# Attention: shifts of v ahead of the next x, and c tiles between the y_low operations

## The edit

SyncE no longer waits for the whole of x at the head of a batch and no longer issues the next batch's x there. It issues the first three tiles' shifts first, with the loads of rows 2 and 3 between them, and the next x in four pieces after tiles 1 to 4. VectorE and ScalarE make c tiles 0 and 1 between the four y_low operations of the first half, c tiles 3 and 4 between those of the second, and tiles 2, 5, 6, 7 in the iterations 2, 4, 5, 6. GpSimd's taps run two tiles ahead instead of one. The semaphores of the stored rows start at one instead of zero. The diff is cut only by small parts.

```diff
--- before.py
+++ after.py
@@ -42,6 +42,9 @@
 EPS = 1e-5
 LEAD = 3
 
+C_Y = {0: 0, 4: 3}
+C_AT = {2: 2, 4: 5, 5: 6, 6: 7}
+
 
 FREE = 1
 SUMS = 8
@@ -52,6 +55,8 @@
           ("y", 1, 0): (6,), ("y", 1, 1): (7,), ("y", 1, 3): (8,), ("exp", 4): (9,), ("exp", 5): (10, 11),
           ("exp", 6): (12, 13), ("exp", 7): (14, 15)}
 NWQ = 4
+
+X_AT = (1, 2, 3, 4)
 LAG = 2
 TR_AT = 10
 
...
@@ -325,8 +330,12 @@
 
         @block.sync
         def _(sp):
-            def load_xT(b):
-                sp.dma_start(xT_raw[:], xT_view[b]).then_inc(raw_loaded, 16)
+            def load_xT(b, c):
+                t = slice(c * XC, (c + 1) * XC)
+                if c == 0:
+
+                    sp.wait_ge(xT_ready, b * NXC)
+                sp.dma_start(xT_raw[:, :, t], xT_view[b, :, :, t]).then_inc(raw_loaded, 16)
 
             def shift(src, dst, to, landed):
 
@@ -353,16 +362,15 @@
 
             def batch(b, last):
 
-                sp.wait_ge(xT_ready, (b + 1) * NXC)
-                if not last:
-                    load_xT(b + 1)
-                else:
-                    for r in STREAM_AT[0]:
-                        stream(r)
                 for i in range(LEAD):
                     shifts(b, i)
+                    if i + 2 < 4:
+                        load_rows(b, i + 2)
                 for it in range(NT):
-                    if last and it:
+                    if last and it == 0:
+
+                        sp.wait_ge(xT_ready, (b + 1) * NXC)
+                    if last:
                         for r in STREAM_AT.get(it, ()):
                             stream(r)
                     if it + LEAD < NT:
@@ -377,6 +385,8 @@
                             sp.dma_start(w1_raw[:, :, f], w1_view[:, :, f]).then_inc(w1_loaded[q], 16)
                     if it >= 3:
                         store(b, it - 3)
+                    if not last and it in X_AT:
+                        load_xT(b + 1, X_AT.index(it))
                 if last:
 
                     sp.wait_ge(score_full[(NT - 1) % 2], B * (NT // 2))
@@ -386,11 +396,11 @@
 
                     wait_full(sp, b, ("av", NT - 1))
                     load_w2(range(NWQ // 2, NWQ))
+                else:
+                    for i in range(2):
+                        load_rows(b + 1, i)
                 store(b, NT - 2)
                 store(b, NT - 1)
-                if not last:
-                    for i in range(4):
-                        load_rows(b + 1, i)
 
             def load_w2(pieces):
                 for q in pieces:
@@ -400,8 +410,8 @@
             def load_rows(b, i, first=False):
                 if not first:
 
-                    sp.wait_ge(x1_stored[i % 4], (b * 2 + i // 4) * 16)
-                sp.dma_start(rows[:, i % 4, :], x_view[b, i]).then_inc(rows_loaded[i % 4], 16)
+                    sp.wait_ge(x1_stored[i % 4], (b * 2 + i // 4) * 16 + FREE)
+                sp.dma_start(rows[:, i % 4, :], x_tiles[b * NT + i]).then_inc(rows_loaded[i % 4], 16)
 
             def store(b, i):
                 sp.wait_ge(x1_ready, b * NT + i + 1)
@@ -434,14 +444,14 @@
                 if c == 0:
                     for tile, src in CONSTS:
                         sp.dma_start(tile[:], src).then_inc(consts_loaded, 16)
-            for i in range(4):
+            for i in range(2):
                 load_rows(0, i, first=True)
 
             sp.wait_ge(consts_set, 3)
             batches(sp, batch)
             sp.wait_ge(consts_loaded, 16 * len(CONSTS))
             for s in x1_stored:
-                sp.wait_ge(s, B * 2 * 16)
+                sp.wait_ge(s, B * 2 * 16 + FREE)
 
         @block.tensor
         def _(pe):
@@ -577,7 +587,7 @@
                 if first:
                     act.wait_ge(first_loaded[c], 16)
                 elif c == 0:
-                    act.wait_ge(raw_loaded, b * 16)
+                    act.wait_ge(raw_loaded, b * NXC * 16)
                 t = slice(c * XC, (c + 1) * XC)
                 act.copy(xT_hi[:, :, t], xT_raw[:, :, t]).then_inc(xhi_done, 1)
 
@@ -589,8 +599,8 @@
                             wait_full(act, b, name)
                             act.activation(yT_hi[:, e, :], main_ps[main_use(name)[0]], ACT.Identity,
                                            bias=u_col[:, e:e + 1]).then_inc(yhi_done, 1)
-                            if it and e == 1:
-                                c_high(b, it - 1)
+                            if e % 2 == 0:
+                                c_high(b, C_Y[it] + e // 2)
                             if last:
                                 sum_abs(name)
                     if it >= 1:
@@ -604,8 +614,8 @@
                                    accum_out=row_sum[:, it:it + 1]).then_inc(probs_ready, 1)
                     if last:
                         sum_abs(("exp", it))
-                    if it != NT // 2 - 1:
-                        c_high(b, it)
+                    if it in C_AT:
+                        c_high(b, C_AT[it])
                 probs_hi(b, NT - 1)
                 scale_diag(b, NT - 1)
                 if last:
@@ -690,13 +700,14 @@
 
             def batch(b, last):
                 taps_of(b, 0)
+                taps_of(b, 1)
                 for it in range(NT):
                     if it >= 3:
                         inv_std(b, it - 3)
                     if it >= 1:
                         rest(b, it - 1)
-                    if it + 1 < NT:
-                        taps_of(b, it + 1)
+                    if it + 2 < NT:
+                        taps_of(b, it + 2)
                 inv_std(b, NT - 3)
                 rest(b, NT - 1)
                 inv_std(b, NT - 2)
@@ -777,6 +788,11 @@
                 dve.tensor_tensor(c_lo[:, i, :], c_sum[:, i % 2, :], c_hi[:, i, :], ALU.subtract).then_inc(
                     c_ready, 1)
 
+            def c_tile(b, it, e):
+
+                i = C_Y[it] + e // 2
+                (c_low if e % 2 else c_add)(b, i)
+
             def residual(b, i):
 
                 s, _ = main_use(("av", i))
@@ -804,11 +820,7 @@
                     if it % (NT // 2) == 0:
                         for e in range(KD):
                             y_low(b, it // (NT // 2), e)
-
-                            if it and e == 0:
-                                c_add(b, it - 1)
-                            if it and e == 2:
-                                c_low(b, it - 1)
+                            c_tile(b, it, e)
                     if it + LEAD < NT:
                         v_out(b, it + LEAD)
                     if it >= 1:
@@ -817,12 +829,12 @@
                     row_max(b, it)
                     if it >= 3:
                         normalize(b, it - 3)
-                    if it != NT // 2 - 1:
-                        c_add(b, it)
+                    if it in C_AT:
+                        c_add(b, C_AT[it])
                     if it >= 2:
                         residual(b, it - 2)
-                    if it != NT // 2 - 1:
-                        c_low(b, it)
+                    if it in C_AT:
+                        c_low(b, C_AT[it])
                 row_scales(b, NT - 1)
                 probs_low(b, NT - 1)
                 normalize(b, NT - 3)
@@ -864,7 +876,7 @@
                 dve.wait_ge(thr_step, 4)
 
             dve.memset(ones[:], 1.0).then_inc(ones_set, 1)
-            for n, s in enumerate((*main_taken, *tr_taken)):
+            for n, s in enumerate((*main_taken, *tr_taken, *x1_stored)):
                 dve.memset(free_cells[:, n:n + 1], 0.0).then_inc(s, FREE)
             dve.wait_ge(wv_hi_done, 1)
             dve.tensor_tensor(wv_lo, wv_raw[:], wv_hi, ALU.subtract).then_inc(wv_ready, 1)
```

More of the change, by code:

```diff
@@ L192, in build @@
         diag = sb(att, "diag", [NT])
-        free_cells = sb(att, "free_cells", [4])
+        free_cells = sb(att, "free_cells", [8])
         diag_junk = sb(att, "diag_junk", [P])
@@ L300, in attention @@
         xT_view = xT.rearrange("b (k p) s -> b p k s", p=P)
-        x_view = x.rearrange("b (t p) d -> b t p d", p=P)
+        x_tiles = x.rearrange("b (t p) d -> (b t) p d", p=P)
         x1_view = x1_dram.rearrange("(b t p) d -> b t p d", p=P, t=NT)
```

## What the kernel has to compute

```python
# attention layer, per batch (8 batches of 1024 rows, width 512)
qkv = x @ W_qkv + b_qkv;  q, k, v = split(qkv)
A = softmax(causal(q @ k.T / sqrt(512)))
C = w0 * v_prev + w1 * v + w2 * v_next      # v shifted by one row up and down
out = A @ C - diag(A)[:, None] * (w2 * v_next)
x = layernorm(x + out)
# feed-forward layer, weights rounded to -1, 0, 1 times a scale
h = gelu(x @ ternary(W1).T + b1)
x = layernorm(x + h @ ternary(W2).T + b2)
```

## The kernel as it stood

| what | value |
|---|---|
| median of 3 executions | 1820.54 us (1818.59 to 1821.45) |
| the profiled execution's own time | 1821.44 us |
| its span | 1819.6 us |
| TensorE matmul (PE) busy | 1759.3 us, 97% |
| VectorE (DVE) busy | 1315.2 us, 72% |
| GpSimd (POOL) busy | 592.3 us, 33% |
| ScalarE (ACT) busy | 483.9 us, 27% |
| DMA of the next x | 7 transfers, 2048 KB each, 10.3 us from issue to landing |
| DMA of a shift of v | 64 up and 64 down, 224 KB each, 2.5 us to landing |

### One profiled run, no edit

How to read it: one execution, slowest core, us unless ns; L and a number is a source line. 1 busy time by engine, 2 the same in 40 slices (tenths; PEclk the granted TensorE clock), 3 DMA queues, 4 the chain that set the end, 5 groups by cost and what they waited for, 6 DMA issues and landing times.

```text
span 1819.6 us, 23503 instructions
## 1 busy us (share of the span) xinstructions
PE 1759.3 (97%) x8034; PEld 1451.1 (80%) x8034; DVE 1315.2 (72%) x2351; ACT 483.9 (27%) x807; POOL 592.3 (33%) x583
## 2 busy tenths in 40 slices
PE   9998999999999998989999999999999999999998
PEld 6787877878787787878788888888888888888886
DVE  3796868678686867868987767776667766776664
ACT  2232323223232322345222222221222222222221
POOL 1555546364654636464211111111011110111110
PEclk9999999999999999999999999999999999999999
DMA  7215142422414242267301120111101121111201
GB/s 251 65 65 150 63 144 69 138 65 74 143 58 150 64 138 73 72 190 261 132 24 68 49 70 23 69 46 69 61 31 69 46 69 43 49 53 62 69 0 46
DMA packets 82526, 153.92 MB, mean 85 GB/s; under 512 B 11840, under 2 KB 14144, under 8 KB 81984
## 3 DMA queue, kind: packets, MB, share of 16 engines
q1 hardware_dynamic: 82496, 153.53, 25.9%
HBM read 86.39 MB, written 33.55 MB: 66 GB/s over the span
## 4 chain that ended last, share of the span: by engine, by line
PE 76%; DVE 16%; issue 3%; DMA 2%; ACT 1%; POOL 1%; SPq 1%; DVEq 0%; POOLq 0%
PE psum L451 26%; PE psum L976 24%; PE psum L990 24%; DVE c_sum L768 2%; DVE c_sum L772 1%; PE psum L486 1%; DVE rows L797 1%; DVE neg_max L763 1%; DMA v_prev<-zero_row 1%; DVE rows L785 1%; DVE c_lo L777 1%; PE psum L559 1%; DVE v L733 1%; DVE w2t L242 1%; DVE w_below L240 1%
## 5 line engine op out<-in xcount | busy, mean ns | idle before, releaser
L990 PE MATMUL psum<-w2t,hid_hi 128*128 128x512 f32 x1024 | 399.3, 390 | 4.7 <-DVE hid_lo L1106 4.7
L976 PE MATMUL psum<-x1T_hi,weights 128*128 128x512 f32 x1024 | 399.0, 390 | 0.9 <-issue 0.9
L990 PE MATMUL psum<-w2t,hid_lo 128*128 128x512 f32 x1024 | 399.3, 390 | 0.0
L976 PE MATMUL psum<-x1T_lo,weights 128*128 128x512 f32 x1024 | 398.4, 389 | 0.0
L1029 ACT ACTIVATE hid<-psum,b_col 128x512 f32<-128x512 f32 x256 | 176.6, 690 | 723.1 <-PE psum L976 718.4
L1104 DVE CAST hid_hi<-hid 128x512 fp32r<-128x512 f32 x256 | 125.5, 490 | 240.2 <-ACT hid L1029 239.3
L990 PEld LDWEIGHTS psum<-w2t,hid_hi 128*128 128x128 f32 x1024 | 192.7, 188 | 45.6 <-issue 5.5
L976 PEld LDWEIGHTS psum<-x1T_hi,weights 128*128 128x128 f32 x1024 | 192.4, 188 | 41.3 <-issue 1.3
L990 PEld LDWEIGHTS psum<-w2t,hid_lo 128*128 128x128 f32 x1024 | 192.4, 188 | 39.9
L976 PEld LDWEIGHTS psum<-x1T_lo,weights 128*128 128x128 f32 x1024 | 192.4, 188 | 39.8
L1057 POOL TENSOR_TENSOR var_eps<-mean_var,pool_const 128x1 f32<-128x1 f32 x64 | 22.2, 347 | 568.3 <-DVE mean_var L1120 568.3
(11 more groups left out here) (92 smaller groups left out, 2785.1 us busy)
## 6 DMA issues: line engine op xcount, KB each, us to landing
rows<-x_in SPq DMA_DIRECT2D x64, 256.0 KB, 2.9
x_scratch<-rows SPq DMA_DIRECT2D x64, 256.0 KB, 2.0
stage<-x_scratch SPq DMA_DIRECT2D x16, 1024.0 KB, 5.5
out<-stage SPq DMA_DIRECT2D x15, 1024.0 KB, 4.3
stage<-xT_in SPq DMA_DIRECT2D x7, 2048.0 KB, 10.3
v_prev<-v SPq DMA_DIRECT2D x64, 224.0 KB, 2.5
v_next<-v SPq DMA_DIRECT2D x64, 224.0 KB, 2.5
x_in<-x_scratch SPq DMA_DIRECT2D x14, 1024.0 KB, 5.6
```

Of the source, the lines that this page charges most:

```text
L976: mm = pe.matmul(main_ps[f % 2], w1t[:, d, f * P:(f + 1) * P], part[:, u, d, :], start=(d == 0 and part is x1T_hi), stop=(d == KD - 1 and ...
L990: mm = pe.matmul(out_ps[t], part[:, f % 4, t * P:(t + 1) * P], w2t[:, f, :], start=(f == 0 and part is hid_hi), stop=(f == KF - 1 and part ...
```

## Timing with the edit

The edit cost 3.5% of the run time.

The changed kernel took 1883.58 us (median of 4, 1882.13 to 1885.5) against 1820.22 us before: a ratio of 1.035, 95% interval 1.0334 to 1.0365. It is 63 us slower.

The account below looks back on a forecast made before the run. PE bounds the kernel almost everywhere; about 25 of 30 us return from tiles 0 to 3 and about 2 of 8 from tile 4, so 1820.5 - 27 = 1793.5, predicted as 1794 us, range 1782 to 1809.

Parts of the forecast that it names:

- Where time could be returned: PE's idle time in attention, 41.0 us in the whole trace, about 5.1 in each of eight batches, is all that can return.
- That c tiles 0 and 1 fit the gap: In the y stage VectorE has 7.3 us free; the two tiles, estimated at 4.1 to 9.4 us, mostly fit.
- That the taps come in time: With the shifts in front, GpSimd's first tap should start some 8 us earlier, before the sum needs it.
- That the shifts of tiles 4 to 7 have two tiles of slack: In the queue, the four pieces of x share with these shifts, which have two tiles to spare; no time given.
- The way to slower: In both y stages c operations hold up y_low; PE loses say 6 us a batch against 4: 1836; slower 0.06.

## Looking back

### Why the prediction was wrong

**The main cause.** Work was placed ahead of work that PE needs, on engines that run in program order, at a time when its own inputs were not there; and they were late because of a one-row copy that stands last in SyncE's queue. With that one copy moved to the front, and nothing else changed, the changed kernel falls from 1883.58 to 1835.87 us. With c tiles 0 and 1 put back where they were it takes 1845.95, with the taps one tile ahead again 1867.80, with both 1830.14, and with the first weight loads of the last batch ahead of the shifts as well 1819.60, the time before (ratio 1.0005, interval 0.9993 to 1.0017). So the loss is 37.6 us for the two c tiles and 15.8 net for the taps two tiles ahead, each measured alone and 53.4 together, and about 10 for the weight loads behind the shifts, measured with both undone. The 47.7 us of the row copy are not a further share: they are what most of these losses hung on.

**Where time could be returned: right.** The prediction took 41.0 us of PE idle time in attention as all that could be won, most of it waits for the probabilities and for v behind a busy VectorE. The changed kernel has those gone: 21.4 to 0.4 us, and 14.5 us to none. VectorE is busy for 17.08 us in the stretch around tiles 0 to 3, as forecast (about 18). Its adds of a tap sum to c also became shorter, 0.69 us at the median against 1.57. But against the 35.5 us of waits that went stand 81.0 that came: 42.9 for yT_lo, the low part of y that VectorE makes, where there was none, and 43.2 instead of 5.1 for the residual.

**That c tiles 0 and 1 fit the gap: right in length.** Their six VectorE operations take 6.5 us in the batch that was read (0.68 + 1.73 + 1.62 + 1.11 + 0.69 + 0.68), inside the estimate of 4.1 to 9.4. Length was not what mattered. The stretch that the prediction took for the y stage also began about 5 us too late: v tile 2 left its bank at 245.23, so y began there and not at 250.00.

**That the taps come in time: this step failed.** The prediction followed the first of three tap operations: some 8 us earlier, "before the sum needs it". That one came 9.8 us earlier (0.43 us after v tile 2 begins to leave its bank, where it had been 10.2). But the sum needs the third operation, and the second waits for the row of the next tile, whose copy is issued last. Counted from v tile 2's leaving, the tap sum was ready after 15.9 us before (261.12 against 245.23) and after 9.4 us in the changed kernel (267.30 against 257.87): 6.5 us earlier. The add that uses it moved from 16.6 us (261.80) to 4.8 us (about 262.7), 11.8 us earlier. The consumer moved further than its input, and VectorE stood 4.67 us, ScalarE 7.82 and PE 5.16. VectorE and GpSimd in the kernel before (v tile 2 leaves; the add; the tap sum):

```profile
245.23 0.69 DVE L733 TENSOR_TENSOR v<-psum,bv_row 128x512 f32<-128x512 f32 x1 [2.03 <-PE psum L451]
261.80 1.56 DVE L772 TENSOR_TENSOR c_sum<-c_sum,v_prev 128x512 f32<-128x512 f32 x1
```

```profile
259.83 1.29 POOL L672 TENSOR_TENSOR v_prev<-v_prev,v_next 128x512 f32<-128x512 f32 x1
```

**That the shifts of tiles 4 to 7 have two tiles of slack: this step failed too.** Putting the taps two tiles ahead took the slack from GpSimd's other work: adding the diagonal's rest now stands behind the taps of two tiles on, the shifts four tiles on wait for that rest, and the taps three tiles on wait for a row behind those shifts. The ring takes 7.2 to 7.6 us a tile, and the inverse deviation that GpSimd makes for tile 0 hangs behind it, so that PE waits 43.2 us in all for the residual, 5.1 before. With the taps one tile ahead again that wait is 6.0 us, though the pieces of x stand where the change put them.

On a semaphore wait in that queue the Trainium skill, page "DMA: Bandwidth & Descriptors", section "Anatomy of one DMA — SWDGE (gpsimd) path", says that DMA engines don't wait on semaphores themselves and that the issuing sequencer does so before dispatch. The trace agrees for SyncE: rest of tile 0 runs from 286.98 to 288.27, the held copies go out at 288.29, and the row copy that needed no such wait goes out behind them at 289.73.

**The clock: a term that was missing.** Behind each of the sixteen long waits (4.9 to 8.2 us) PE ran for a while at the lower of its two clock levels, 1.2 GHz instead of 2.4: after a wait of 5.16 us twelve matmuls of 512 columns took 4.35 us at a mean granted clock of 0.63, the next twelve 2.71 at 1.00; over the whole span the clock was 0.976 (0.993 before). PE's busy time grew by 14.9 us with the same instructions; why not by 26, sixteen times 1.6, was not taken apart. With the row copy in front, a wait of 2.61 us was followed by twelve such matmuls in 4.14 us, and one of 2.71 us in a later batch by none that were slower (granted clock 1.00). The Trainium skill, page "TensorE: Matmul & The Clock Gate", section "What's actually happening", has the same two levels, with the lower one for an array that has been idle; the trace agrees, as consecutive matmuls start 0.43 us apart right behind the wait of 5.16 us and 0.23 among the second twelve.

**The way to slower was named, and priced too low.** The prediction's strongest case against itself had c operations that wait for taps and hold up y_low in both y stages, 6 us against 4 in each batch, 1836 us. The stall in the first y stage came that way, 5.2 us a batch; the one in front of the second, 4.9, had another cause, the late inverse deviation; and the clock came on top. It held this for the less likely case as it had not followed the tap sum's last input.

**Open.** With the row copy in front nearly 17 us remain. The profiled execution of that kernel, the fastest of its four, shows 10.2 of them: its span is 1829.8 us against 1819.6, with 46.0 us of PE's waits in attention against 41.0, and PE busy for 1764.5 us against 1759.3. Of its waits 26.6 us are for yT_lo, among them 2.8 in the last batch behind the first weight load, and 4.5 are for the residual in the last batch; those for the probabilities and v are 10.5 instead of 35.9. What the other three executions, 4 to 7 us longer, add was not profiled. The row copy in front together with the weight loads in front wasn't run.

### What to carry to other kernels

Before an operation is moved ahead of others on an in-order engine, take the last input of its whole chain, not the first, and compare how far the input and the operation each move on one common clock. In a queue with six small copies a tile, the copy that completes the neighbour's work goes first; and running one producer further ahead delays everything that stands behind it on its engine, here a 0.55 us operation that PE's bank hung on. A stall of PE can also cost the clock behind it: here 1.6 us more behind one of 5.2 us, and 1.4 behind one of 2.6.

### What the runs showed of the hardware

A copy of a single row of 2 KB takes 0.55 us of SyncE's queue to issue, and each of the two parts of a 127-row shift (224 and 30 KB) 0.72 to 0.76 at the median, though they differ so much in size; a tile's shifts occupy the queue for some 4 us, longer than a transfer takes to land (1.6 us for the row, 2.5 for a shift). The Trainium skill, page "DMA: Bandwidth & Descriptors", section "Issuing engines are not separate DMA queues", calls the time to initiate a DMA usually small beside the DMA itself. The trace does not agree here: for the one row it is about a third of the 1.6 us to landing, and the row that completes tile 0 went out 7.9 us after the first of the twelve copies, for the eleven ahead of it.
